# The first product of a graph network in plain fp32 instead of three fp32r products

### What does this kernel compute?

```python
def _layernorm(x, axis=-1, eps=1e-05):
    m = jnp.mean(x, axis=axis, keepdims=True)
    v = jnp.var(x, axis=axis, keepdims=True)
    return (x - m) / jnp.sqrt(v + eps)

# x: 1250 x 768, W_ah: 768 x 768, src and dst: 40000 each and 1250 loops
x1 = jax.nn.relu(_layernorm(x) @ W_ah + b_ah)
xs = [jax.nn.relu(gat_conv(x1, src, dst, W, a_s, a_d, b)) for W, a_s, a_d, b in ...]   # three layers, 4 heads
x = x + jax.nn.relu(jnp.concatenate(xs, axis=1) @ W_out + b_out)
x = x + experts(_layernorm(x))
```

### Which lines change?

The rows and the weights of this product stay plain fp32, in one tile each, and a group is 6 products instead of 18. ScalarE's copy of a transposed tile from PSUM stays; VectorE's `low` for the rows, ScalarE's high parts and GpSimd's low parts of the weights are gone. All six blocks of the weights are loaded at the start from ScalarE's queue. `layernorm_kept` is `layernorm_turned` with `keep` in place of `high` and `low`; its `load`, `measure`, `root` and `normalise` do what they did.

```diff
+    def turn_tile(pe, it, k, ident):
+        pe.wait_ge(s["normed"], it * 2 + (k + 1))
+        pe.wait_ge(s["kept"], it * 2 + (k + 1))
+        for c in range(KD):
+            last = pe.transpose(turn[:, k, c // 3, (c % 3) * P:(c % 3 + 1) * P],
+                                xn[:, k, c * 128:(c + 1) * 128], ident[0:P, 0:P])
+        last.then_inc(s["turned"], 1)
+
+    def keep(act, it, k):
+        act.wait_ge(s["turned"], it * 2 + (k + 1))
+        for h in range(2):
+            at = bass.ds(it * (2 * P) + k * P, P)
+            last = act.activation(xt[:, 3 * h:3 * h + 3, at],
+                                  turn[:, k, h, 0:3 * P].rearrange("p (c n) -> p c n", c=3), ACT.Copy)
+        last.then_inc(s["kept"], 1)
...
-        xt_hi = sb("enc_xt_hi", [128, KD, NPAD], F32R)
-        xt_lo = sb("enc_xt_lo", [128, KD, NPAD], F32R)
-        w = sb("enc_w", [128, RING, D], F32)
-        w_hi = sb("enc_w_hi", [128, KD, D], F32R)
-        w_lo = sb("enc_w_lo", [128, KD, D], F32R)
+        xt = sb("enc_xt", [128, KD, NPAD], F32)
+        w = sb("enc_w", [128, KD, D], F32)
...
-                for c in range(RING, KD):
-                    sp.wait_ge(w_lo_made, c - RING + 1)
-                    sp.dma_start(w[:, c % RING, :], w_dram[c * 128:(c + 1) * 128, :]).then_inc(w_in[c % RING], 16)
...
-                with pool.Fori(0, KD) as c:
-                    pool.wait_ge(w_hi_made, c + 1)
-                    cc = bass.ds(c, 1)
-                    pool.tensor_tensor(w_lo[:, cc, :], w[:, bass.ds(c % RING, 1), :], f32(w_hi[:, cc, :]),
-                                       ALU.subtract).then_inc(w_lo_made, 1)
...
                     for c in range(KD):
-                        for w_part, x_part in ((w_hi, xt_hi), (w_hi, xt_lo), (w_lo, xt_hi)):
-                            last = pe.matmul(acc[:, m % 2, 0:BLK], w_part[:, c, ms], x_part[:, c, at],
-                                             start=(c == 0 and w_part is w_hi and x_part is xt_hi),
-                                             stop=(c == KD - 1 and w_part is w_lo))
+                        last = pe.matmul(acc[:, m % 2, 0:BLK], w[:, c, ms], xt[:, c, at], start=(c == 0), stop=(c == KD - 1))
...
-                for c in range(RING):
-                    act.dma_start(w[:, c, :], w_dram[c * 128:(c + 1) * 128, :]).then_inc(w_in[c], 16)
+                for c in range(KD):
+                    act.dma_start(w[:, c, :], w_dram[c * 128:(c + 1) * 128, :]).then_inc(w_in, 16)
...
-                for c in range(KD):
-                    act.wait_ge(w_in[c % RING], 16 * (c // RING + 1))
-                    act.activation(w_hi[:, c, :], w[:, c % RING, :], ACT.Copy).then_inc(w_hi_made, 1)
...
-                    for k in range(2):
-                        ln["low"](dve, 2 * b2 + k)
```

More of the change, by code:

```diff
@@ L158, in layernorm_turned, with layernorm_kept, load, measure @@
             "high": high, "store": store, "low": low, "lo_made": s["lo"], "turn": turn}
+def layernorm_kept(nc, sem, name, x_dram, xt, pre, xin):
+    sb = lambda n, shape, dt: pre.enter_context(nc.sbuf_tensor(f"{name}_{n}", shape, dt))
+    xn = sb("xn", [P, 2, D], F32)
+    stats = sb("stats", [P, NT, 2, 6], F32)
+    mv = sb("mv", [P, NT, 2], F32)
+    veps = sb("veps", [P, NT], F32)
+    sd = sb("sd", [P, NT], F32)
+    rs = sb("rs", [P, NT], F32)
+    t1 = sb("t1", [P, NT], F32)
+    turn = pre.enter_context(nc.psum_tensor(f"{name}_turn", [128, 2, 2, 512], F32))
+    PAIRS = NT // 2
+    s = {k: sem(f"{name}_{k}") for k in ("measured", "var", "sdev", "step", "normed", "turned", "kept")}
+    x_in = [sem(f"{name}_x_in{p}") for p in range(3)]
+    def load(sp, a, b):
+        for p in range(a, b):
+            if p >= 3:
+                sp.wait_ge(x_in[p % 3], LANDED)
+            for r0, r1 in ROWS:
+                sp.dma_start(xin[r0:r1, 2 * p:2 * p + 2, :],
+                             x_dram[2 * p * P:(2 * p + 2) * P, :].rearrange("(t n) d -> n t d", t=2)[r0:r1, :, :]
+                             ).then_inc(x_in[p % 3], 16)
+    def measure(dve):
+        for p in range(PAIRS + 1):
+            if p < PAIRS:
+                dve.wait_ge(x_in[p % 3], LANDED * (p // 3 + 1))
+                for t in (2 * p, 2 * p + 1):
+                    for h in range(2):
+                        last = dve.bn_stats(stats[:, t, h, :], xin[:, t, h * 384:(h + 1) * 384])
+                last.then_inc(s["measured"], 1)
+            if p:
+                dve.wait_ge(s["measured"], p)
+                for t in (2 * p - 2, 2 * p - 1):
+                    last = dve.bn_aggr(mv[:, t, :], stats[:, t, :, :])
+        n = [0]
+        def step(ins):
+            n[0] += 1
+            ins.then_inc(s["step"], 1)
+            dve.wait_ge(s["step"], n[0])
+        step(last)
+        dve.tensor_scalar(veps[:, :], mv[:, :, 1], EPS, None, ALU.add).then_inc(s["var"], 1)
+        dve.wait_ge(s["sdev"], 1)
+        step(dve.reciprocal(rs[:, :], sd[:, :]))
+        step(dve.tensor_tensor(t1[:, :], rs[:, :], rs[:, :], ALU.mult))
+        step(dve.tensor_tensor(t1[:, :], t1[:, :], veps[:, :], ALU.mult))
+        step(dve.tensor_scalar(t1[:, :], t1[:, :], -0.5, 1.5, ALU.mult, ALU.add))
+        step(dve.tensor_tensor(rs[:, :], rs[:, :], t1[:, :], ALU.mult))
+    def root(act):
+        act.wait_ge(s["var"], 1)
+        act.activation(sd[:, :], veps[:, :], ACT.Sqrt).then_inc(s["sdev"], 1)
+    def normalise(dve, t):
+        if t >= 2:
+            dve.wait_ge(s["turned"], t - 1)
+        dve.tensor_scalar(xn[:, t % 2, :], xin[:, t, :], mv[:, t, 0:1], rs[:, t:t + 1],
+                          ALU.subtract, ALU.mult).then_inc(s["normed"], 1)
+    def turn_tile(pe, it, k, ident):
[7 more added lines that the diff above has]
+        act.wait_ge(s["turned"], it * 2 + (k + 1))
+        for h in range(2):
+            at = bass.ds(it * (2 * P) + k * P, P)
+            last = act.activation(xt[:, 3 * h:3 * h + 3, at],
+                                  turn[:, k, h, 0:3 * P].rearrange("p (c n) -> p c n", c=3), ACT.Copy)
+        last.then_inc(s["kept"], 1)
+    return {"load": load, "measure": measure, "root": root, "normalise": normalise, "turn_tile": turn_tile,
+            "keep": keep, "kept": s["kept"]}
@@ L161, in count_and_encode @@
 def count_and_encode(nc, sem, ident, src, dst, cnt_dram, x_dram, w_dram, b_dram, x1_stack):
-    RING = 3
     LN_PAIRS = NT // 2
@@ L213, in count_and_encode @@
             pass
-        ln = layernorm_turned(nc, sem, "ln1", x_dram, xt_hi, xt_lo, ctx, xin)
+        ln = layernorm_kept(nc, sem, "ln1", x_dram, xt, ctx, xin)
         ps_c = ctx.enter_context(nc.psum_tensor("ps_c", [128, 2, 512], F32))
         acc = ctx.enter_context(nc.psum_tensor("enc_acc", [128, 2, 512], F32))
-        w_in = [sem(f"enc_w_in{c}") for c in range(RING)]
+        w_in = sem("enc_w_in")
         bias_in = sem("enc_bias_in")
-        w_hi_made = sem("enc_w_hi_made")
-        w_lo_made = sem("enc_w_lo_made")
         padded = sem("enc_padded")
@@ L286, in _ @@
                 pool.memset(nothing[:, :], 0.0).then_inc(emptied, 1)
-                pool.memset(f32(xt_hi[:, :, N:NPAD]), 0.0).then_inc(padded, 1)
-                pool.memset(f32(xt_lo[:, :, N:NPAD]), 0.0).then_inc(padded, 1)
-                with pool.Fori(0, KD) as c:
-                    pool.wait_ge(w_hi_made, c + 1)
-                    cc = bass.ds(c, 1)
-                    pool.tensor_tensor(w_lo[:, cc, :], w[:, bass.ds(c % RING, 1), :], f32(w_hi[:, cc, :]),
-                                       ALU.subtract).then_inc(w_lo_made, 1)
+                pool.memset(xt[:, :, N:NPAD], 0.0).then_inc(padded, 1)
             @block.tensor
@@ L309, in _ @@
                 pe.wait_ge(emptied, 1)
-                pe.sem_inc(ln["lo_made"], 2)
+                pe.sem_inc(ln["kept"], 2)
                 pe.sem_inc(r_made, 2)
@@ L349, in _ @@
                         bucket(b2, k, spans[k])
-                pe.wait_ge(padded, 2)
-                pe.wait_ge(w_lo_made, KD)
-                pe.wait_ge(ln["lo_made"], NT + 2)
+                pe.wait_ge(padded, 1)
+                pe.wait_ge(w_in, 16 * KD)
+                pe.wait_ge(ln["kept"], NT + 2)
                 with pe.Fori(0, NBLK) as nb:
@@ L397, in _ @@
                     for k in range(2):
-                        ln["high"](act, b2, k)
+                        ln["keep"](act, b2, k)
                     for k in range(2):
```

### Where does the old version spend its time?

How to read it: one execution, slowest core, us unless ns; L and a number is a source line. 1 busy time by engine, 2 the same in 40 slices (tenths; PEclk the granted TensorE clock), 3 DMA queues, 4 the chain that set the end, 5 groups by cost and what they waited for, 6 DMA issues and landing times. The chain is left out here.

```text
span 1793.5 us, 24649 instructions
## 1 busy us (share of the span) xinstructions
PE 1386.6 (77%) x7824; PEld 1244.1 (69%) x7825; DVE 1140.8 (64%) x1775; ACT 500.1 (28%) x851; POOL 287.3 (16%) x279
## 2 busy tenths in 40 slices
PE   2779975367896956999999992999976156988885
PEld 1337732247685956999999992899974045888784
DVE  7776553359999955898998972333323885445442
ACT  2122322211120122554545433322202101334221
POOL 2000000127261000000000001200000401445453
PEclk9569965579897987999999996899996555999997
DMA  5000003633331369621222206611103312566744
GB/s 146 14 22 30 25 32 96 179 109 101 99 115 46 104 149 203 160 73 55 71 77 65 56 22 185 193 52 52 53 28 112 106 37 85 134 148 146 185 87 91
DMA packets 79566, 167.74 MB, mean 94 GB/s; under 512 B 14660, under 2 KB 42334, under 8 KB 78005
## 3 DMA queue, kind: packets, MB, share of 16 engines
q1 hardware_dynamic: 56391, 116.91, 23.1%
q0 software_dynamic: 7040, 25.17, 7.0%
q10 hardware_dynamic: 16074, 24.86, 5.0%
HBM read 114.56 MB, written 52.35 MB: 93 GB/s over the span
## 5 line engine op out<-in xcount | busy, mean ns | idle before, releaser
L1091 PE MATMUL at_acc<-at_h,at_q 125*125 (+1 forms) x2400 | 397.0, 329 | 37.6 <-DVE at_q L1037 37.6
L1091 PEld LDWEIGHTS at_acc<-at_h,at_q 125*125 125x125 f32 x2400 | 396.2, 189 | 38.4 <-issue 38.4
L803 DVE CUSTOM_DVE_ANT_0 pj_junk<-pj_as_bc,far 125x1250 bf16<-125x1250 f32 x120 | 220.3, 1899 | 20.0 <-DMA pj_as_bc<-as_dram 20.0
L1022 DVE SCALAR_TENSOR_TENSOR at_x<-at_d_bc,src_score 125x1250 f32<-125x1250 f32 x120 | 181.6, 1514 | 43.9 <-DMA at_cntt<-cntt_dram 23.1
L978 ACT ACTIVATE at_x<-at_x,src_score 125x1250 f32<-125x1250 f32 x120 | 158.1, 1338 | 147.0 <-DVE at_x L1022 146.9
L1037 DVE SCALAR_TENSOR_TENSOR at_q<-at_x,at_cntt 125x1250 f32<-125x1250 f32 x120 | 174.3, 1454 | 4.6 <-ACT at_x L978 4.6
L326 PE MATMUL ps_c<-b1h,a1h 125*128 x476 | 114.0, 369 | 25.9 <-issue 18.3
L1143 POOL TENSOR_TENSOR mx_w_lo<-mx_w,mx_w_hi 128x768 fp32r<-128x768 f32 x9 | 18.3, 2038 | 571.4 <-ACT mx_w_hi L1191 571.4
L326 PEld LDWEIGHTS ps_c<-b1h,a1h 125*128 x476 | 47.6, 104 | 88.4 <-issue 54.0
L1260 PE MATMUL mx_acc<-mx_w_hi,mx_emb_hi 128*125 128x384 f32 x360 | 94.9, 345 | 2.5 <-DVE mx_emb_lo L1211 1.4
L476 DVE TENSOR_TENSOR b1h<-cols,col_t 125x1256 f16 x119 | 95.9, 805 | 0.0
(11 more groups left out here) (291 smaller groups left out, 2576.5 us busy)
## 6 DMA issues: line engine op xcount, KB each, us to landing
ex_w<-in_w_dram SPq DMA_DIRECT2D x16, 1152.0 KB, 6.7
at_d_bc<-dd_dram SPq DMA_DIRECT2D x12, 1093.8 KB
h_dram<-pj_ht ACTq DMA_DIRECT2D x30, 337.8 KB
agg_dram<-at_agg SPq DMA_DIRECT2D x12, 840.0 KB
mx_a_in<-agg_dram ACTq DMA_DIRECT2D x30, 336.0 KB
pj_w<-in_W_dram SPq DMA_DIRECT2D x18, 384.0 KB, 4.6
mx_w<-in_W_out_dram SPq DMA_DIRECT2D x18, 384.0 KB, 3.6
at_h<-h_dram SPq DMA_DIRECT2D x2, 3377.5 KB
```

Of the source, the lines that this page charges most:

```text
L803: dve.tensor_tensor_reduce(out=junk[:, j % 2, :], in0=as_bc[:, h % 2, :], in1=far[:, j, :], scale=1.0, scalar=-3e38, op0=ALU.add, op1=ALU.max,
L1022: dve.scalar_tensor_tensor(out=x[:, i % XB, :], in0=d_bc[:, k, 0, :], scalar=src_flat[:, bass.ds(at, 1)], in1=d_bc[:, k, 1, :], op0=ALU.ad ...
L1091: last = pe.matmul(acc[:, b, o * CH:(o + 1) * CH], q[:, i % QB, j * P:(j + 1) * P], hs, start=(i == 0 and o == 0), stop=(i == NT - 1), ski ...
```

### How long did it take before?

| stretch, us | what runs | PE busy | DVE busy | granted clock |
|---|---|---|---|---|
| 0 to 50 | loads, edge lists, measuring of the rows | 14.44 | 37.02 | 0.95 |
| 50 to 100 | transposes and buckets | 38.48 | 38.39 | 0.64 |
| 140 to 160 | groups and buckets | 18.96 of 20 | 13.60 | 1.00 |
| 160 to 180 | groups and buckets | 18.68 of 20 | 13.05 | 1.00 |
| 180 to 200 | groups and buckets | 18.97 of 20 | 12.38 | 1.00 |
| 250 to 260 | buckets alone | 6.69 of 10 | 5.26 | 0.50 |

### What was predicted before the run?

The prediction took TensorE to pace the stage where the groups run: 14 us more for the product, less 1 us at the start and 2 us of VectorE's low parts, 11 us more, giving 1803 us, range 1795 to 1811.

### What happened to the run time?

Run time went up by 0.75%.

The kernel after takes 1806.41 us, the median of 4 runs (1804.38 to 1808.21), against 1792.95 us for the kernel before, 4 runs as well (one more than at its first timing above). The ratio is 1.0075, with a 95% interval of 1.0058 to 1.0093. The forecast was 1803 us, in a range of 1795 to 1811.

A forecast was written before the change was run, and what follows sets the result against it.

The forecast's parts named there:

- The price of a pass, estimated from attention: First stage's groups on TensorE: attention's 0.162 us per 193-column pass, scaled to 418 columns, gives about 0.35 us; 14 us more.
- The rival, a pass held by its weight load: Groups' product on TensorE: passes could take 0.19 us, set by weight load not columns; kernel 1769 us; chance of faster 0.09.
- The start, 1 us: Start, paced by VectorE: without GpSimd's low parts of the weights it may end 1 to 2 us sooner; 1 us counted.
- VectorE's low parts, 2 us: First stage's five turns: VectorE loses 1.91 us of low parts in each, but TensorE mostly paces; 2 us gain counted.
- the 9.5 us: VectorE's low parts of the rows over five turns, 1.91 us each; the forecast counted 2 us of it as gain.
- the 3 us that it had credited wrongly: The two gains subtracted in the forecast's sum: 1 us at the start and 2 us for VectorE's low parts.
- 11 us forecast: Whole kernel: 14 us more for the product, less 1 and 2 us of gains; later stages simply shift.

### Why was the forecast right, and which of its terms were not?

**The main cause.** In plain fp32 a call of this product with 418 columns costs TensorE 0.70 us (two passes, 0.35 us apart), while one fp32r product costs 0.19 us. One call replaces three products, so 0.70 us stands in the place of 0.57. A group went from 3.63 to 4.40 us at clock 1.00, and 18 groups from 67.43 to 81.81 us, on the engine that paced the stage: TensorE was busy 18.96 of 20 us before and 19.27 after. With the product alone changed in the kernel before, the kernel took 1806.67 us against 1793.50. With it put back in the changed kernel (high parts only, summed three times and scaled by a third, and six copies on ScalarE that round the weights), it took 1792.67 against 1793.81. Both halves of the swap agree.

**The price of a pass, estimated from attention.** The forecast took the attention stage's 308 passes of 193 columns in 50 us, scaled by columns, and got 0.35 us a pass and 14 us in all. Measured: 0.35 us and 14.38 us. This step held. The first group, which begins at half clock in both kernels, grew by 1.37 us (5.57 to 6.94), the other 17 by 0.77 each. The Trainium skill, "FP8 and Floating Point Precision", section "TensorE Precision Notes", says that true FP32 takes four passes through the array. If each of the four took one cycle a column, which that section does not say, 418 columns at 2.4 GHz would make 0.697 us, an estimate from that page. The trace agrees in time with its 0.70 us per call, but lists two instructions per call and not four.

**The rival, a pass held by its weight load.** By it, a group's 12 passes would have taken 2.3 us, and the kernel 1769 us. The trace after excludes it: a pass took 0.35 us, and in each the loader stood idle for 0.16. The forecast said that nothing in the profile before could exclude it, for want of a plain fp32 product of another width. But fp32r products there already show that a load listed with 0.19 us does not hold a product for 0.19 us. These are products of 256 columns with full 128 x 128 weights, and of 418 columns with weights only 8 wide, both at clock 1.00:

```profile
1640.20 0.28 PE L1914 MATMUL ex_ps<-ex_xg_hi,ex_w_lo 128*128 128x256 f32 x1
1640.21 0.19 PEld L1914 LDWEIGHTS ex_ps<-ex_xg_hi,ex_w_hi 128*128 128x128 f32 x1
1640.32 0.28 PE L1914 MATMUL ex_ps<-ex_xg_hi,ex_w_hi 128*128 128x256 f32 x1
1640.32 0.19 PEld L1914 LDWEIGHTS ex_ps<-ex_xg_lo,ex_w_hi 128*128 128x128 f32 x1
1640.43 0.28 PE L1914 MATMUL ex_ps<-ex_xg_lo,ex_w_hi 128*128 128x256 f32 x1
...
383.12 0.35 PE L844 MATMUL pj_tp<-x_lo,pj_wa_hi 128*8 128x418 f32 x1
383.12 0.09 PEld L844 LDWEIGHTS pj_tp<-x_hi,pj_wa_hi 128*8 128x8 f32 x1
383.31 0.35 PE L844 MATMUL pj_tp<-x_hi,pj_wa_hi 128*8 128x418 f32 x1
```

With the same load of 0.19 us the products of 256 columns come every 0.11 us, so loads overlap. With loads of half that length the products of 418 columns still come every 0.19 us, as in the groups before. So the columns set the price of the fp32r products too, although their loader shows no pause. The Trainium skill, "Perfetto Trace Analysis", section "Identifying the Most-Contended Engine", calls matmul busy time a bad measure of how close TensorE is to its roofline and names MFU (the arithmetic done, as a share of the peak) and the busy share of the weight loads in its place. Here that share fell from 15.03 to 10.07 us of 20 (140 to 160 us) while TensorE stayed the pacing engine and the groups became slower. So in this case the share alone does not show the limit; MFU was not taken.

**The start, 1 us.** The forecast had VectorE end the start 1 to 2 us sooner. This step failed. VectorE did get through the edge lists 2.7 us sooner, at 18.0 us instead of 20.7. Two of its operations no longer ran beside GpSimd's subtractions: the strip operation (0.42 us instead of 1.90), which the forecast had named, and the test of the buckets (0.24 instead of 1.73), which it had not. Before, both had ended just behind a subtraction, at 14.55 us behind 14.28 and at 9.92 behind 9.88. Then VectorE waited 3.56 us for the bucket ranges, and the first transpose came 0.27 us later than before. In both kernels 6.53 MB are moved in the first 27 us. The forecast named the early weight loads as what might eat the gain. In the four traces with all six loads at the start, VectorE waits 3.6 to 4.8 us for that copy, and the first transpose starts at 34.8 to 35.3 us. In the two with the old order it doesn't wait, and the transpose starts at 34.6 and 34.7 us. The rows are late too: the last load of rows, which waits for an earlier one to land, is issued at 18.0 us instead of 14.6. That the weight loads caused this is an inference; no run changed them alone.

**VectorE's low parts, 2 us.** The forecast let 2 of the 9.5 us count. This step failed too. With the low parts put back the kernel took 1806.70 us against 1806.41, and the first group started no later (132.6 us against 133.7). From the first transpose to the first group the three kernels with this work took 97.6 to 98.2 us, the three without it 98.3 to 98.9. So all 9.5 us were slack, as far as a scatter of about 1 us lets one see, and not 7.5 of them.

**What the sum missed.** The bucket parts between the groups lost 2.56 us, which the forecast didn't have. It is luck that it stands almost exactly in the place of the 3 us that it had credited wrongly, and so 11 us forecast and 13.5 measured lie closer than the terms do. The shortening belongs to the product's form: bucket parts sum to 39.47 us in the kernel before with plain fp32 products, and to 41.47 in the changed kernel with 18 fp32r products. A granule is four short products. Only parts with three granules changed, from up to 3.25 us down to about 2.27. In none of them does the profile name VectorE as what ended a wait of TensorE. This is the longest such part of the kernel before:

```profile
195.79 0.81 DVE L476 TENSOR_TENSOR b1h<-cols,col_t 125x1256 f16 x1
...
197.13 2.11 PE L326 MATMUL ps_c<-b1h,a1h 125*128 x12
...
198.43 0.10 PEld L326 LDWEIGHTS ps_c<-b1h,a1h 125*128 x1 [0.20 <-issue]
```

The last one-hot tile was there at 196.60 us (195.79 + 0.81), the third granule's first weights came at 198.43. The cause shown is "issue". With 12 long passes in the place of 18 short products TensorE's sequencer may come further ahead during a group and have the third granule ready; that is a guess, and the cause of the shortening stays open.

### What carries over to other kernels?

A plain fp32 product in place of a three-part fp32r product saves the work of splitting but not TensorE time (0.70 us against 3 x 0.19 us at 418 columns), so it costs where TensorE sets the pace. Price it by a product of the same type elsewhere in the trace, from start to start, scaled by columns at the same clock. Pauses of the weight loader, as here 0.16 us in each pass, show that a product does not wait for its weights. A loader without pauses does not show the opposite: compare products of two widths, or with weights of two widths, as the 256 and 418 columns above. When an experiment alters values and not only work, count the instructions of every loop that depends on data before whole times are compared: here x1 three times too large made the kernel 27 us faster, with 13 granules of expert rows instead of 15.

### What did the runs show of the hardware?

One call in plain fp32 stands as two instructions, each with its own weight load, and each takes 0.35 us for 418 columns and 0.162 us for 193, at clock 1.00; both are 0.84 ns a column. The fp32r products came every 0.19 us with 418 columns, whether their weights were 128 wide (loads listed with 0.19 us) or 8 wide (0.09 us), and every 0.11 us with 256 columns and weights 128 wide; that is 0.44 to 0.46 ns a column. A weight load listed with 0.19 us thus overlaps with the next one. Two short VectorE operations that ran beside a GpSimd subtraction in fp32 took 1.5 us longer each (1.73 us instead of 0.24, 1.90 instead of 0.42). The bucket parts behind 12 plain fp32 passes sum to 39.5 us over 18 groups, those behind 18 fp32r products to 41.5 to 42.1.
